# ScalarE marks W2's lower comparisons, batch 1's layer norm and row terms stand sooner, the projection two key tiles later

**Profile.** The page is one execution under the profiler, slowest core; times in us unless marked ns, Lnnn a source line. Parts: engine busy times, 40 slices in busy tenths (PEclk is TensorE's granted clock), DMA queues, the critical chain, the costliest instruction groups (busy, mean ns, idle before and its releaser), DMA issues.

```text
span 291.6 us, 5422 instructions
## 1 busy us (share of the span) xinstructions
PE 277.0 (95%) x2012; PEld 268.1 (92%) x2012; DVE 208.6 (72%) x704; ACT 164.3 (56%) x312; POOL 80.5 (28%) x72
## 2 busy tenths in 40 slices
PE   5989999959999999999999999998999999999795
PEld 5988999949999999979999999998999999999794
DVE  3877799994976589797576589797577477445753
ACT  1727985710293987560194987561094996531752
POOL 1150940997201076000101067000101059001010
PEclk9999999997999999999999999999999999999999
DMA  6999415000240153300160162400060130000002
GB/s 191 369 278 379 146 51 177 2 1 0 64 163 2 36 180 121 109 2 0 27 201 3 36 180 75 152 2 1 8 219 0 38 108 2 0 2 1 1 2 72
DMA packets 22738, 24.81 MB, mean 85 GB/s; under 512 B 4020, under 2 KB 18872, under 8 KB 22712
## 3 DMA queue, kind: packets, MB, share of 16 engines
q1 hardware_dynamic: 21624, 24.20, 25.9%
q10 hardware_dynamic: 1088, 0.27, 0.4%
HBM read 22.37 MB, written 2.10 MB: 84 GB/s over the span
## 4 chain that ended last, share of the span: by engine, by line
PE 66%; DVE 14%; ACT 13%; issue 3%; DMA 2%; SPq 0%; DVEq 0%
PE s_ps L504 19%; PE acc L692 19%; PE e_ps L504 12%; PE e_ps L499 8%; PE acc L725 6%; DVE cT_lo L1027 3%; ACT e_ps L871 3%; ACT pt_hi L876 2%; ACT probs L822 2%; DMA wT<-in_L_xattn_Wk_dram 2%; DVE junk L1127 1%; ACT pt_hi L808 1%; ACT wabs L845 1%; DVE pt_lo L996 1%; ACT c_hi L830 1%
## 5 line engine op out<-in xcount | busy, mean ns | idle before, releaser
L692 PE MATMUL acc<-pt_hi,c_hi 128*128 128x256 f32 (+1 forms) x208 | 61.1, 294 | 0.0
L692 PE MATMUL acc<-pt_hi,c_lo 128*128 128x256 f32 (+1 forms) x208 | 58.9, 283 | 0.0
L692 PE MATMUL acc<-pt_lo,c_hi 128*128 128x256 f32 (+1 forms) x208 | 58.8, 283 | 0.0
L504 PE MATMUL s_ps<-cT_hi,qT_hi 128*128 128x400 f32 (+1 forms) x128 | 48.0, 375 | 4.5 <-DVE qT_lo L991 3.4
L996 DVE TENSOR_TENSOR pt_lo<-e_ps,pt_hi 128x512 fp32r<-128x512 f32 (+1 forms) x64 | 37.0, 586 | 15.4 <-ACT pt_hi L808 14.5
L438 POOL TENSOR_TENSOR c_lo<-c_raw,c_hi 128x1024 fp32r<-128x1024 f32 (+1 forms) x16 | 31.2, 1990 | 53.5 <-ACT c_hi L830 43.4
L481 POOL TENSOR_TENSOR xr<-xr,tb 128x256 f32<-128x256 f32 x16 | 12.1, 777 | 119.2 <-DVE xn L1118 119.2
L808 ACT ACTIVATE pt_hi<-e_ps 128x512 fp32r<-128x512 f32 (+1 forms) x64 | 31.6, 510 | 23.6 <-PE e_ps L499 23.6
L504 PE MATMUL s_ps<-cT_hi,qT_lo 128*128 128x400 f32 (+1 forms) x128 | 44.6, 348 | 0.0
L504 PE MATMUL s_ps<-cT_lo,qT_hi 128*128 128x400 f32 (+1 forms) x128 | 44.6, 348 | 0.0
L1064 DVE CUSTOM_DVE_ANT_0 probs<-s_ps,mbias 128x402 f32<-128x402 f32 (+1 forms) x64 | 36.5, 570 | 11.3 <-issue 11.0
(11 more groups left out here) (124 smaller groups left out, 590.2 us busy)
## 6 DMA issues: line engine op xcount, KB each, us to landing
cT_raw<-in_ctx_turned_dram SPq DMA_DIRECT2D x12, 512.0 KB, 5.2
c_raw<-in_ctx_dram SPq DMA_DIRECT2D x4, 1536.0 KB
xr<-in_x_dram SPq DMA_DIRECT2D x4, 512.0 KB, 4.2
out_dram<-xr SPq DMA_DIRECT2D x7, 256.0 KB, 2.1
mask_i<-in_mask_SxS_ik_dram SPq DMA_DIRECT2D x4, 400.2 KB, 8.4
xl<-in_x_dram SPq DMA_DIRECT2D x3, 512.0 KB, 4.0
w1raw<-in_L_ffn_W_dram SPq DMA_DIRECT2D x1, 1024.0 KB, 10.4
w2raw<-in_L_ffn_W_dram SPq DMA_DIRECT2D x1, 1024.0 KB, 12.6
```

Of the source, the lines that this page charges most:

```text
L504: ins = nc.tensor.matmul(ps, l, r, start=start and i == 0, stop=stop and i == len(parts) - 1)
L692: ins = nc.tensor.matmul(acc[h][:, d * D:(d + 1) * D], l, r, start=k == 0 and d == 0 and i == 0, stop=k == KT - 1 and d == DC - 1 and i == ...
```

**Timings so far.**

| | before |
|---|---|
| median time | 293.19 us |
| profiled execution: time / span | 293.41 / 291.6 us |
| TensorE busy | 277.0 us (95%) |
| VectorE busy | 208.6 us (72%) |
| ScalarE busy | 164.3 us (56%) |
| GpSimd busy | 80.5 us (28%) |
| mean granted TensorE clock | 0.994 |

**Computes.**

```python
def _ternary(w):
    scale = jnp.maximum(jnp.mean(jnp.abs(w)), 1e-08)
    return jnp.clip(jnp.round(w / scale), -1.0, 1.0)     # -1, 0 or 1
xn = _layernorm(x)
q, k, v = xn @ Wq + bq, ctx @ Wk + bk, ctx @ Wv + bv
scores = jnp.where(mask == 0, -1e9, q @ k.T / 4)
attn = softmax(scores) @ v
x = x + tanh(g_xattn) * (attn @ Wo + bo)
h = gelu(_layernorm(x) @ _ternary(W1).T + b1)
x = x + tanh(g_ffn) * (h @ _ternary(W2).T + b2)
```

**Modification.** ScalarE makes each piece's lower mark from W2 in two passes, Relu(-t - w) into a new tile and Sign of that, at entries `b0` to `b3` of the first batch. GpSimd keeps two passes a piece: w > t, now written over `w2raw` in place, and the subtraction. In the first batch, the layer norm of batch 1 and its row terms stand two chunks sooner at first and five key tiles sooner at the end. In all batches but the last, the first scores N0 and N1 stand one key tile later; the projection O0 stands at key tile 4 in place of 2 in the middle batches and stays at 5 in the first. The second layer norm's pieces stand at key tile 5 (before: 6 in the first batch, 4 in the others). A1 and A3 stand one later.

```diff
-       {1: ["K2"], 2: ["Q1", "K3", "O0"], 4: ["N0"], 5: ["N1"], 9: ["N2"]}]
+       {1: ["K2"], 2: ["Q1", "K3"], 4: ["O0"], 5: ["N0"], 6: ["N1"], 9: ["N2"]}]
...
-FIRST_KEY = [{1: ["S1", "S2"], 4: ["A0"], 6: ["A1"]},
-             {3: ["A2"], 5: ["O0"], 7: ["A3"]}]
+FIRST_KEY = [{1: ["S1", "S2"], 4: ["A0"], 7: ["A1"],
+              11: ["b0"], 12: ["b1"]},
+             {3: ["A2", "b2"], 5: ["O0", "b3"], 8: ["A3"]}]
...
 LN_AT = (10, 11, 12, 13, 14, 15, 16, 18, 20, 26)
-
-LN2_KEY = (4, 4, 4)
-FIRST_LN2_KEY = (6, 6, 6)
+FIRST_LN_AT = (8, 9, 10, 11, 12, 13, 14, 15, 16, 21)
+
+LN2_KEY = (5, 5, 5)
...
-                    pool.wait_ge(xn_ready, 2)
-                    pool.wait_ge(e_free, at.use("S2") + 1)
                     for i in range(4):
-                        tiles, mark = slice(2 * i, 2 * i + 2), far_below[:, i % 2, :]
-                        mark = mark.rearrange("p (a n) -> p a n", a=2)
-                        if i >= 1:
-                            pool.wait_ge(far_ready, i)
-                        w = w2raw[:, tiles, :]
-                        nc.gpsimd.tensor_scalar(mark, w, thr[:, 1, 1:2], None, ALU.is_lt
-                                                ).then_inc(far_mark, 1)
-                        nc.gpsimd.tensor_scalar(far_above[:].rearrange("p (a n) -> p a n", a=2), w,
+                        tiles = slice(2 * i, 2 * i + 2)
+                        pool.wait_ge(mark_step, 2 * i + 1)
+                        nc.gpsimd.tensor_scalar(w2raw[:, tiles, :], w2raw[:, tiles, :],
                                                 thr[:, 1, 0:1], None, ALU.is_gt
-                                                ).then_inc(far_mark, 1)
-                        pool.wait_ge(far_mark, 2 * i + 2)
-                        nc.gpsimd.tensor_tensor(w2T[:, tiles, :],
-                                                far_above[:].rearrange("p (a n) -> p a n", a=2),
-                                                mark, ALU.subtract).then_inc(far_ready, 1)
+                                                ).then_inc(far_above, 1)
+                        pool.wait_ge(far_above, i + 1)
+                        pool.wait_ge(mark_step, 2 * i + 2)
+                        nc.gpsimd.tensor_tensor(w2T[:, tiles, :], w2raw[:, tiles, :],
+                                                pair(far_below[:, i % 2, :]), ALU.subtract
+                                                ).then_inc(far_ready, 1)
...
+            def mark_tile(i):
+
+                if i == 0:
+                    act.wait_ge(e_free, Batch(0).use("S2") + 1)
+                else:
+                    act.wait_ge(mark_step, 2 * i)
+                nc.scalar.activation(pair(under[:]), w2raw[:, 2 * i:2 * (i + 1), :], ACT.Relu,
+                                     bias=thr[:, 1, 1:2], scale=-1.0).then_inc(mark_step, 1)
+                act.wait_ge(mark_step, 2 * i + 1)
+                if i >= 2:
+                    act.wait_ge(far_ready, i - 1)
+                nc.scalar.activation(far_below[:, i % 2, :], under[:], ACT.Sign
+                                     ).then_inc(mark_step, 1)
...
-                ln = {} if at.last else dict(zip(LN_AT, (
+                ln = {} if at.last else dict(zip(FIRST_LN_AT if at.first else LN_AT, (
...
-                pieces_at = FIRST_LN2_KEY if at.first else LN2_KEY
+                pieces_at = LN2_KEY
```

More of the change, by code:

```diff
@@ L126, in uses @@
     order += plan["tail"]
-    return plan, [u for u in order if u[0] not in "NFEKA"]
+    return plan, [u for u in order if u[0] not in "NFEKAb"]
 FIRST_PLAN, FIRST = uses(True, False)
@@ L220, in build @@
         far_below, _ = region("far_below", [P, 2, 2 * D], BF16)
-        far_above, _ = region("far_above", [P, 2 * D], BF16)
+        under, _ = region("under", [P, 2 * D], BF16)
         xn2, xn2_at = region("xn2", [P, TT, D], F32)
@@ L285, in build @@
         x_loaded, xt_ready = [sem("x_loaded0"), sem("x_loaded1")], sem("xt_ready")
-        far_mark, far_ready = sem("far_mark"), sem("far_ready")
+        mark_step, far_ready = sem("mark_step"), sem("far_ready")
+        far_above = sem("far_above")
         bv_loaded, cT_far = sem("bv_loaded"), sem("cT_far")
@@ L323, in key_columns, with pair @@
             return slice(512 * g, min(512 * (g + 1), KEYS))
+        def pair(ap):
+            return ap.rearrange("p (a n) -> p a n", a=2)
         def y_out(at, t):
@@ L523, in scores @@
                     else:
-                        pe.wait_ge(cT_split, 4 * b + (g - 1))
+                        pe.wait_ge(cT_split, 4 * b - 2 + (g + 1))
                         pe.wait_ge(e_free, Batch(b - 1).use("Q1") + 1)
@@ L707, in step @@
                     end_product(at, int(name[1:]))
-                elif name[0] not in "KA":
+                elif name[0] not in "KAb":
                     one(at, name)
@@ L921, in step @@
                     columns_high(at.b + 1, int(name[1:]))
+                elif name[0] == "b":
+                    mark_tile(int(name[1:]))
                 elif name[0] not in "NFEA":
@@ L1045, in one @@
             def one(at, name):
+                if name[0] == "b":
+                    return
                 if name[0] == "K":
```

**Predicted.** TensorE was taken to set the pace almost everywhere, 277.0 us busy of 291.6. Gains of 2.4 + 1.5 + 1.6 = 5.5 us gave 293.2 - 5.5 = 287.7; predicted 287.8 us, 8 times in 10 between 285.8 and 291.0.

**After the run.** Faster: a run takes 1.4% less time than it did.

The changed kernel takes 288.85 us (median of 4 runs, 288.42 to 289.60), beside 293.76 us for the kernel before (4 runs). The medians differ by 4.9 us. The measured ratio is 0.9858 (95% interval 0.9818 to 0.9899), which is 4.2 us, and the spans of the two profiled executions (291.6 and 287.0 us) differ by 4.6 us.

What follows compares the result with a forecast made beforehand.

Steps and rivals of the forecast that it cites:

- The two projection waits: At the projection in two later batches: projection two key tiles on, both 0.8 us TensorE waits go, 1.6 us gained.
- The clock: TensorE behind batch 1's first scores: granted clock averages 0.95 over 35 us, costing 1.75 us; 1.5 of it goes.
- VectorE and GpSimd: Before Q1's low part: marks on ScalarE take away one of three GpSimd passes; VectorE gains 1 to 2 us.
- the next one: The second low column split on VectorE, taken at 1.21 us against 2.00 for the first, started inside a GpSimd subtraction.
- The term that was mis-sized: Batch 1's first scores: TensorE's wait for Q1's low part shrinks from 3.4 to about 1 us, gaining 2.4.
- only reorders: VectorE, busy throughout from 50 to 61.5 us: earlier layer norm and row terms only reorder its work; no size given.
- The way to a slower kernel: ScalarE's eight passes before Q1's and attention's high parts: wait grows some 2.5 us, about 295 us; chance of slower 0.05.

**Why the prediction was right, and which term was off.**

**The main cause.** Before the change TensorE, busy 95% of the span, stood 3.4 us at batch 1's first scores (it waited for the low part of the queries, Q1, that VectorE makes behind a backlog), ran at half its clock behind that (granted 0.50 from 67 to 69 us), and stood 0.8 us at the projection in each of two middle batches. The change puts more TensorE work ahead of these places and makes VectorE quicker before the first. The order of the plan (first scores one key tile later, projection two) is the larger part: alone it takes the kernel from 293.27 to 289.90 us. The marks (W2's lower comparisons) on ScalarE added to it bring 287.84. The sooner layer norm and row terms, the third part, add nothing that shows to that: with all three the kernel took 288.85 and, again, 288.40 us.

**The two projection waits: right.** 1.6 us was forecast for standing the projection two key tiles later. From batch 1's fourth score to the end the trace is 1.6 us shorter, a new wait of 0.3 us in the first batch included. With the marks alone, or the layer norm alone, these waits stayed; with the order alone they went.

**The clock: right.** 1.5 us was forecast, from a granted clock that averaged 0.95 over 35 us behind the long wait. In the profiled executions the same TensorE work behind the wait took 12.19 us before and 10.70 us with the marks alone, where the clock held: 1.5 us. Whether the clock falls is not the same in every run, as the last section says.

**VectorE and GpSimd: right in the mechanism.** It was forecast that VectorE gains 1 to 2 us before Q1's low part, since GpSimd's marks slowed it. With only these marks moved to ScalarE the stretch from the first column split to Q1's low part took 7.91 us, before 9.35: 1.44 us. The split that took 2.00 us before had started at 54.70 inside a GpSimd subtraction that ran from 54.44 to 55.61; with the marks moved it took 1.23. No run tells the GpSimd pass that is gone from the later start of the others (51.04 us before, 55.98 with the marks alone), so it is open whether holding GpSimd back alone would do the same. The Trainium skill, "SBUF — State Buffer", section "Summary: rules for kernel authors", says that where a VectorE instruction with two SBUF inputs meets a GpSimd instruction that reads SBUF, the second one to issue is blocked until the first has finished. By that rule, the trace agrees for this split: both its inputs lie in SBUF, and it ended at 56.70, 1.09 us after the subtraction, about one undisturbed split later. It does not agree for the next one, which the prediction took as undisturbed: it started at 59.23 inside a GpSimd compare and still took 1.21 us.

```profile
58.11 1.79 POOL L471 TENSOR_SCALAR far_above<-w2raw,thr 128x512 bf16<-128x512 f32 x1
```

So not every meeting of the two engines costs VectorE a whole GpSimd instruction here (GpSimd's times in a profile are rough), and what the marks cost is read from the whole stretch: 1.44 us.

**The term that was mis-sized.** The long wait was to shrink from 3.4 to about 1 us, a gain of 2.4. Up to batch 1's first scores, one key tile of TensorE work counted in, the changed kernel gained 1.5 us in the first profile, 0.4 of it by first weights that happened to come sooner, and 1.9 us when it was run again, with first weights as late as before. The step that failed was that placing layer norm and row terms earlier "only reorders" VectorE's work. It put the first statistics ahead of the load of their tokens: VectorE stood 1.21 us for it, and TensorE's waits at 33 to 47 us grew from 0.4 to 2.4 us. Of these 2.0 us, 1.2 went when the load had landed in time, in the profile of the changed kernel run again; the other 0.8 stayed and belong to the new order of VectorE's work. Without that part the gain up to the first scores was 2.4 us by the same reckoning, 0.2 of it by the first weights, the wait there was 1.2 us, and the kernel took 287.84 us, which is the forecast 287.8. For the kernel as it was changed the forecast is 0.6 to 1 us low. Whether the whole of the difference to 288.85 and 288.40 us is the load stays open: the intervals overlap, and in one profile of the changed kernel VectorE did not wait for the load.

**The way to a slower kernel** was that ScalarE's eight passes, ahead of the high parts of Q1 and of the attention, hold VectorE up, with about 295 us. Four of the eight stood there; the other four came behind Q1's high part, from 62.79 us on. The four do hold VectorE up: two of its three short waits for ScalarE, 0.53 + 0.19 = 0.7 us in the changed kernel, stand behind them. The third, 0.27 us at the high part of Q0, is not theirs, for with the layer norm and row terms sooner alone, and the marks on GpSimd, it was 0.26 us. Q1's low part still came 0.77 us sooner, and TensorE came later to the first scores, by 2.0 us of other waits (2.4 - 0.4) and by the key tile's 0.7 us, so no wait was left there.

**What to carry to other kernels.**

Where the busiest engine waits for a backlog on another, first move its own independent work ahead of the wait: that costs no work and alone gave 3.4 us here, where the whole change gave 4.9. Then look for a third engine that slows the one with the backlog, by comparing one instruction's durations beside it and without it (2.00 and 1.23 us). Moving work sooner on an engine that is busy without a break does not make it quicker. It cuts the long wait behind it into short ones, which alone won 1.5 us here by the clock and nothing that shows beside the other two parts, and it can put that engine in front of a load that has not landed, so read the load's landing time first.

**What was not expected of the hardware.**

The clock behind the wait does not fall in every execution of one program. A mean granted clock of 0.994 or less stood in 19 of the 22 runs of the kernel before that were timed beside the experiments, in 3 of 6 with the marks alone, in 2 of 4 with the order alone, in 1 of 10 with the layer norm and row terms sooner alone, and in none of the 16 runs that had both the order and the marks. So part of what a shorter wait wins is that it makes the lower clock rarer. The times mostly go with it: in the last timing two runs of the kernel before had 1.000 and took 292.0 us, three had 0.993 or 0.994 and took 293.2 to 293.3 us. They do not always: one of the 22 had 1.000 and took 293.6 us, and with the order alone the two runs at 0.994 were only 0.5 us longer than the two at 1.000. How long the wait was in the runs without a kept trace is not known.

ScalarE's eight passes for the marks (0.72 us for Relu, 0.63 us for Sign in the changed kernel) ran between its other functions with no table load among them.
